# Selective scan: drive product and recurrence of each state in two parts each, interleaved

### Which function is being tuned?

```python
# layer 1, the part that the change touches: B=2, L=192*192, Dn=192 channels, N=8 states, K=4 directions
def _selective_scan(u, delta, A, Bs, Cs, D, delta_bias):
    delta = jax.nn.softplus(delta + delta_bias[None, :, :, None])
    ...
    def step(h, inp):
        d, ut, bt, ct = inp
        h = jnp.exp(d[..., None] * A) * h + (d * ut)[..., None] * bt[:, :, None, :]
        y = jnp.einsum('bkdn,bkn->bkd', h, ct)
        return (h, y)
    _, ys = jax.lax.scan(step, h0, (dl, ul, bl, cl))
    return jnp.moveaxis(ys, 0, -1) + D[None, :, :, None] * u

xz = x @ in_proj_w.T
xf, z = jnp.split(xz, 2, axis=-1)
xc = silu(depthwise conv3x3(xf) + conv_b)
xs = the four directions: rows, columns, and both reversed
x_dbl = jnp.einsum('bkdl,kcd->bkcl', xs, x_proj_w)
dts, Bsx, Csx = jnp.split(x_dbl, [R, R + N], axis=2)
dts = jnp.einsum('bkrl,kdr->bkdl', dts, dt_projs_w)
A = -jnp.exp(A_logs)
out_y = _selective_scan(xs, dts, A, Bsx, Csx, Ds, dt_projs_b)
y = the sum of the four directions, each turned back
y = layernorm(y) * ln_w + ln_b
return (y * jax.nn.silu(z)) @ out_proj_w.T
```

### Which lines change?

Before, a state took two VectorE instructions: the drive over three channel blocks (1155 elements per partition) and the scan over the same (1154). After, it takes four: `drive_two` and `scan_two` over the two channel blocks that come first in the direction of the scan, `drive_one` and `scan_one` over the third, which starts from its own carry. The order on the engine is scan_one of the state before, drive_two, drive_one, scan_two. Each wait is for the instruction before the neighbour. GpSimd, ScalarE and TensorE wait for the second drive and the second scan of a state where they waited for the only one.

```diff
--- before.py
+++ after.py
@@ -1435,6 +1435,7 @@
         drive_done, scan_done, prod_done, carry_done, acc_done, y_done = map(
             sem, ("drive_done", "scan_done", "prod_done", "carry_done", "acc_done", "y_done"))
         start_done, quad_done, high_full = map(sem, ("start_done", "quad_done", "high_full"))
+        drive_two_done, scan_two_done = map(sem, ("drive_two_done", "scan_two_done"))
 
         def direction(block, turn, k):
 
@@ -1825,33 +1826,49 @@
                 if turn == 0:
                     dve.sem_inc(y_done, NJ)
 
-                def drive_in(it, q, n):
+                two_j = slice(1, NJ) if rev else slice(0, NJ - 1)
+                one_j = slice(0, 1) if rev else slice(NJ - 1, NJ)
+
+                def spread_out(js, w):
+                    return bbank[:, 0:w].rearrange("p (o t) -> p o t", o=1).broadcast_to([128, js.stop - js.start, w])
+
+                def drive_two(it, q, n):
                     g = at(it, q) * N + n
                     if n == 0:
                         dve.wait_ge(du_ready, at(it, q) + 1)
                     dve.wait_ge(b_ready, g + 1)
                     dve.wait_ge(start_done, g + 1)
-                    dve.wait_ge(scan_done, g + 4)
-                    dve.tensor_tensor(drive, du[q % 2][:, :, :],
-                                      bbank[:, 0:LINE + 1].rearrange("p (o t) -> p o t", o=1).broadcast_to([128, NJ, LINE + 1]),
+                    if later(g):
+                        dve.wait_ge(scan_two_done, g)
+                    dve.tensor_tensor(drive[:, two_j, :], du[q % 2][:, two_j, :], spread_out(two_j, LINE + 1),
+                                      ALU.mult).then_inc(drive_two_done, 1)
+
+                def drive_one(it, q, n):
+                    dve.wait_ge(scan_done, at(it, q) * N + n + 4)
+                    dve.tensor_tensor(drive[:, one_j, 0:LINE], du[q % 2][:, one_j, 0:LINE], spread_out(one_j, LINE),
                                       ALU.mult).then_inc(drive_done, 1)
 
-                first = NJ - 1 if rev else 0
-
-                def scan(it, q, n):
-                    g = at(it, q) * N + n
-                    dve.wait_ge(decay_ready, g + 1)
-                    dve.wait_ge(drive_done, g + 1)
-                    dve.wait_ge(carry_done, g + START)
-                    dve.wait_ge(prod_done, g + 1)
-                    run = slice(0, NJ * (LINE + 1) - 1)
+                def run_scan(n, run, first):
                     a, h = (t[n % 4][:, :, :].rearrange("p j t -> p (j t)")[:, run] for t in (decay, state))
                     d = drive_b[:, run]
                     if rev:
                         a, d, h = a[:, ::-1], d[:, ::-1], h[:, ::-1]
-                    sc = dve.tensor_tensor_scan(out=h, data0=a, data1=d, initial=carry[:, n, first:first + 1],
-                                                op0=ALU.mult, op1=ALU.add)
-                    sc.then_inc(scan_done, 1)
+                    return dve.tensor_tensor_scan(out=h, data0=a, data1=d, initial=carry[:, n, first:first + 1],
+                                                  op0=ALU.mult, op1=ALU.add)
+
+                def scan_two(it, q, n):
+                    g = at(it, q) * N + n
+                    dve.wait_ge(decay_ready, g + 1)
+                    dve.wait_ge(drive_two_done, g + 1)
+                    dve.wait_ge(carry_done, g + START)
+                    dve.wait_ge(prod_done, g + 1)
+                    lo = two_j.start * (LINE + 1)
+                    run_scan(n, slice(lo, lo + 2 * LINE + 1), NJ - 1 if rev else 0).then_inc(scan_two_done, 1)
+
+                def scan_one(it, q, n):
+                    dve.wait_ge(drive_done, at(it, q) * N + n + 1)
+                    lo = one_j.start * (LINE + 1)
+                    run_scan(n, slice(lo, lo + LINE), 0 if rev else NJ - 1).then_inc(scan_done, 1)
 
                 def take_y(it, q, j):
                     i = q // SUBS % 2
@@ -1865,17 +1882,23 @@
 
                 def step(it, q, last, before):
                     for n in range(N):
-                        drive_in(it, q, n)
+                        if n:
+                            scan_one(it, q, n - 1)
+                        elif before:
+                            scan_one(*before, N - 1)
+                        drive_two(it, q, n)
+                        drive_one(it, q, n)
                         if before and n == TAKE:
                             take_y(*before, 0)
                         if before and n == TAKE + 1:
                             take_y(*before, 2)
-                        scan(it, q, n)
+                        scan_two(it, q, n)
                         if before and n == TAKE:
                             take_y(*before, 1)
 
                 dve.wait_ge(ready, turn + 1)
                 pairs(dve, step)
+                scan_one(NPAIR - 1, QS - 1, N - 1)
                 for j in range(NJ):
                     take_y(NPAIR - 1, QS - 1, j)
 
```

### What does the profiler show before the change?

One profiled execution on the slowest core, in us unless ns is written; L12 is line 12 of the kernel. 1 busy time (PEld: TensorE's weight loads), 2 busy tenths in 40 slices (PEclk: granted clock), 3 DMA queues, 4 the chain that ended last, 5 costly groups with the idle time before them and its releaser, 6 DMA issues. The chain is left out here.

```text
span 22202.6 us, 274668 instructions
## 1 busy us (share of the span) xinstructions
PE 19030.7 (86%) x79688; PEld 9345.4 (42%) x79688; DVE 18284.8 (82%) x22051; ACT 11845.6 (53%) x24441; POOL 14382.1 (65%) x6459
## 2 busy tenths in 40 slices
PE   3999999989878888888888888888888888888877
PEld 2666666656543333333333333333333333333355
DVE  6777777764789999997888888899899888888866
ACT  1333333322127777775666665666666566666633
POOL 1222222212119999997888888999999888888822
PEclk9999999989989899898888888888899888888899
DMA  5000000016662222224444343333233344443477
GB/s 117 25 25 27 27 27 27 27 48 195 178 153 78 71 79 78 79 75 85 89 85 92 79 95 86 85 95 97 82 95 96 80 90 91 83 92 79 86 205 208
DMA packets 1862678, 1946.47 MB, mean 88 GB/s; under 512 B 1378876, under 2 KB 1700478, under 8 KB 1811072
## 3 DMA queue, kind: packets, MB, share of 16 engines
q1 hardware_dynamic: 1836800, 1819.19, 34.3%
q0 software_dynamic: 24576, 113.27, 1.3%
HBM read 1412.67 MB, written 519.64 MB: 87 GB/s over the span
## 5 line engine op out<-in xcount | busy, mean ns | idle before, releaser
L1576 PE MATMUL ybank<-prod,ident 128*128 128x384 f32 x18432 | 8168.9, 580 | 769.3 <-DVE yt L1863 760.2
L1852 DVE TENSOR_TENSOR_SCAN state<-decay,carry,drive_b 128x1154 f32<-128x1154 f32 x3072 | 8036.6, 2616 | 596.2 <-DVE drive_b L1835 574.2
L1809 POOL TENSOR_TENSOR prod<-state,cb 128x1152 f32<-128x1152 f32 x3072 | 7642.8, 2494 | 1363.9 <-DVE state L1852 1315.2
L1576 PEld LDWEIGHTS ybank<-prod,ident 128*128 128x128 f32 x18432 | 3652.0, 215 | 5367.5 <-issue 2474.4
L1661 ACT ACTIVATE decay<-delta,a_neg 128x384 f32<-128x384 f32 x9216 | 4962.0, 603 | 32.1 <-POOL delta L1779 24.6
L1835 DVE TENSOR_TENSOR drive_b<-du,bbank 128x1155 f32<-128x1155 f32 x3072 | 4195.7, 1366 | 791.9 <-PE bbank L1567 165.6
L1567 PE MATMUL bbank<-crow,sel 16*128 16x384 f32 x6144 | 2997.9, 569 | 580.2 <-DVE drive_b L1835 550.3
L1671 ACT ACTIVATE du<-carry 128x2 f32<-128x2 f32 x3072 | 631.2, 205 | 3711.3 <-DVE drive_b L1835 3652.5
L343 POOL TENSOR_TENSOR a_centred<-a_xin,a_mean 96x3072 f32<-96x3072 f32 x48 | 322.4, 6717 | 3454.0 <-DMA a_xin<-x 3454.0
L1567 PEld LDWEIGHTS bbank<-crow,sel 16*128 16x128 f32 x6144 | 968.6, 197 | 2027.2 <-DVE drive_b L1835 1314.4
L1557 PE MATMUL pbank<-dts,dtw 25*128 25x384 f32 x2304 | 1141.0, 577 | 708.2 <-ACT relu L1626 683.6
(11 more groups left out here) (159 smaller groups left out, 25018.0 us busy)
## 6 DMA issues: line engine op xcount, KB each, us to landing
cb<-c_rows SPq DMA_DIRECT2D x768, 768.0 KB, 7.8
u<-xc SPq DMA_DIRECT2D x96, 2304.0 KB, 18.8
ysum<-yt SPq DMA_DIRECT2D x96, 2304.0 KB, 10.8
yt<-ysum SPq DMA_DIRECT2D x72, 2304.0 KB, 21.5
c_rows<-xf SPq DMA_DIRECT2D x144, 480.0 KB, 12.9
s_xt<-x SPq DMA_DIRECT2D x12, 4608.0 KB, 28.9
a_xin<-x SPq DMA_DIRECT2D x48, 1152.0 KB, 7.2
x<-a_xin SPq DMA_DIRECT2D x48, 1152.0 KB, 5.6
```

The source lines that it names most:

```text
L1576: mm = pe.matmul(ybank[:, j, 0:LINE], ident[:, :], prod[n % 4][:, j, :], start=n == 0, stop=n == N - 1)
L1809: pool.tensor_tensor(prod[n % 4][:, :, :], state[n % 4][:, :, 0:LINE], cb[q % 2][:, n:n + 1, :].broadcast_to([128, NJ, LINE]), ALU.mult).t ...
L1852: sc = dve.tensor_tensor_scan(out=h, data0=a, data1=d, initial=carry[:, n, first:first + 1], op0=ALU.mult, op1=ALU.add)
```

### How fast was the old version?

| | |
|---|---|
| median of 3 runs | 22209.75 us |
| lowest, highest | 22198.17, 22250.03 us |
| the profiled execution | 22204.52 us, its span 22202.6 us |
| granted TensorE clock, mean | 0.903 |
| busy, share of the span | PE 86%, DVE 82%, POOL 65%, ACT 53% |

### What was predicted before the run?

VectorE was taken to bound the scan stage: 3.7 us gained minus 1.5 us cost, net 2.2 us a block, 845 us over 384 blocks. With a quarter to a third lost, about 600 us less: 21610 us, range 21250 to 22030.

### What happened to the run time?

The kernel now needs 0.72% less time.

The kernel after took 22056.06 us (median of 4 runs, 22041.38 to 22073.04) against 22210.81 us (median of 4 runs) of the kernel before on the same chip: 155 us less, a ratio of 0.9928 with a 95% interval of 0.991 to 0.9945. The forecast was 600 us less, 21610 us, with a range of 21250 to 22030.

A forecast was written before the change was run, and what follows sets the result against it.

The forecast's parts named there:

- What VectorE itself saves: Scan stage, VectorE: net 2.2 us less per block of eight states, 845 us over 384 blocks if VectorE alone set the pace.
- the gaps removed: VectorE between dependent drives and scans: independent neighbours gain 0.36 us after a drive, 0.22 after a scan, 3.7 us a block.
- the fixed cost of two more instructions a state: VectorE in the scan stage: 0.06 us for a drive and 0.13 for a scan, 1.5 us per eight states.
- VectorE's chain in a block: Scan stage: VectorE's own work and gaps per block of eight states, 36.2 us, would fall to 34.0.
- One instruction between hides the wait: VectorE in the scan stage: the small drive, an estimated 0.46 us, covers the 0.26 us wait between dependent instructions.
- How much the other engines take back: Scan stage: growing waits for ybank and bbank lose a quarter to a third of the gain, leaving about 600 us.
- The rival of the forecast: Scan stage: short scan's fixed cost near 0.3 us, bbank refill delays TensorE; states 0.1 us longer, about 22500 us; slower 0.08.

### Why the prediction missed

- **What VectorE itself saves: right.** The forecast set the gaps removed (3.7 us a block) against the fixed cost of two more instructions a state (1.5 us a block) and found 2.2 us less for a block of eight states. In the scan stage from 8300 to 20500 us the kernel before had 2.28 us of gaps between dependent instructions in a block (483 us after drives and 247 us after scans, over 320 blocks), the kernel after none, and its busy time grew by 0.28 us: 2.0 us net, 770 us over 384 blocks. In the pipelined stretch two drives cost 0.05 us more than one (1.31 for 1.26) and two scans 0.11 more (2.64 for 2.53), where 0.06 and 0.13 were estimated. A state fell from 4.38 to 3.95 us. The forecast's 36.2 us for VectorE's chain in a block is 35.9 by busy time and gaps, which changes little.
- **One instruction between hides the wait: right.** The forecast let the small drive of 0.46 us cover the wait of 0.26; it took 0.46 us from start to start, and no gap stands between dependent instructions in the kernel after, save where another engine is late.
- **How much the other engines take back: wrong, and it is the step that failed.** The forecast granted a quarter to a third of the gain, a share for which it gave no working; they took four fifths, and 155 us were left where 600 were forecast (22056 us against 21610). In a block VectorE's wait for the row of B (bbank) grew from 0.41 to 1.71 us, that for the sums (ybank) from 0.93 to 1.26 and idle time without a wait in the profile from 0.35 to 0.49: 1.76 of the 2.0 us. The forecast had named both banks, and TensorE's 32.5 us of work in a block of 38.1, but judged it by that average.
- **The main cause: TensorE's longest states in the column directions.** Of the 770 us that VectorE saved 155 arrived, and more than half of the 615 us between them lies here. In the first three of eight states TensorE also projects u. In the two column directions it reads u with a stride, a matmul takes 870 ns instead of 530, and such a state takes TensorE 4.46 us, against 4.38 of VectorE before and 3.95 now. TensorE then finishes the sums of the block before too late for VectorE's additions of them to yt in the third state, and VectorE waits for ybank. Column directions gained 11.5 us in all, row directions 134.5. The test: with the projection reading consecutive columns, which takes 0.72 us off such a state, the split kernel fell by 357 us, by the profiles 337 of them in the column directions, of 0.72 x 3 x 192 = 415 us taken away. In two stretches of 6500 us in the column directions VectorE's wait for ybank fell from 350 to 65 us, and that for bbank stayed (262 and 265). The split was then worth 501 us, and in the column directions 334 us in place of 11.5.
- **What the same edit shows in the unsplit kernel.** It took 14 us off, with an interval that includes no change. It does not show that VectorE's 4.38 us hid the projection: the unsplit kernel did wait for ybank in the same stretches, 223 us, and with the edit 112. But its wait for bbank rose from 51 to 207 us, and TensorE's granted clock in the column directions fell from 0.88 and 0.87 to 0.85 and 0.84. How the 501 us divide between the split and this fall of the clock is open.
- **What else holds the split kernel.** With the three yt additions of a block put together, so that TensorE no longer stops between them, it took 176 us less (68 us in the row directions, 125 in the column directions, by the profiles). With 4.5 us of POOL's work a block left out it took 299 us less (165 and 142), a sixth of what was left out. So POOL isn't the pacer alone, but it counts: it was busy 92 to 93% of the row directions, and TensorE waits for it through the step sizes. One wait of VectorE for bbank, 0.44 us at 12030.8 us, stands behind a wait of TensorE of 2.38 us until ScalarE had taken the step sizes; from 12032 to 12038 us TensorE's granted clock was then 0.50. Behind a wait of TensorE of 2.1 us for the last yt addition it was 0.52, and six sums took 4.2 us in place of 2.2.
- **The rival of the forecast** was a short scan with a fixed cost of 0.3 us and a tighter refill of bbank that puts TensorE on the path, 22500 us together. The first did not come: two scans cost 0.11 us more than one. The second did: the wait for bbank is the largest of the waits that grew.
- **What stays open.** In the row directions 134 of some 385 us arrived. How the rest divides between the single row of bbank, the yt hand-over, POOL's work and TensorE's stretches at 1.2 GHz isn't settled. A second row of bbank found no bank in PSUM without moving a drive to SBUF, which slowed the scans (2497 us more); leaving out half of TensorE's sums lowered its granted clock from 0.88 to 0.60 and made both kernels slower, by 615 us (split) and by 538 us (unsplit).

### What carries over to other kernels?

Before crediting an engine with a faster loop, compare its new period with the longest single step of each follower, by kind of stage, not with the follower's average: here 3.95 against 4.46 us in three of eight states of half the blocks took nearly all that the change gave there. Then look at where the lag is collected: it didn't show at the next row of B but at ybank. Removing work from TensorE to test whether it paces can mislead, as the granted clock moves too. Making its instructions shorter by their access, with their number kept, moved it less: in the scan stage from 0.89 to 0.87 in the unsplit kernel and not at all in the split one, where leaving out sums took it from 0.88 to 0.60. So the clock is read beside every such run. Splitting an instruction in two to put an independent neighbour between dependent ones cost 0.05 to 0.11 us here and gave back 0.22 after a scan and 0.36 after a drive.

### What was not expected of the hardware?

- Leaving out half of the sums made TensorE slower and not idler: granted clock 0.60 instead of 0.88 in the scan stage, 83% busy with two thirds of the matmuls, and the kernel 615 us longer.
- A scan of 384 elements took 978 to 3630 ns, 1975 on average, with decay and drive in SBUF, and 989 on average with the drive in PSUM. Two that began while an instruction of POOL ran ended 0.82 us after it. POOL's product took the same in both (2495 and 2494 ns). The Trainium skill ("SBUF — State Buffer", Who interferes with whom) says that a VectorE instruction with two SBUF inputs contends with a GpSimd instruction that reads SBUF; the trace agrees, and here VectorE alone paid, 2497 us over the kernel.
- Projecting with a strided read of u took 870 ns a matmul against 530 for the same 384 columns read consecutively.
